# Another order for the opening stretch of a masked attention kernel

**Trace summary.** The page is one execution under the profiler, slowest core; times in us unless marked ns, Lnnn a source line. Parts: engine busy times, 40 slices in busy tenths (PEclk is TensorE's granted clock), DMA queues, the critical chain, the costliest instruction groups (busy, mean ns, idle before and its releaser), DMA issues.

```text
span 767.9 us, 14202 instructions
## 1 busy us (share of the span) xinstructions
PE 735.0 (96%) x5076; PEld 515.0 (67%) x5076; DVE 519.8 (68%) x1265; ACT 515.7 (67%) x663; POOL 419.2 (55%) x286
## 2 busy tenths in 40 slices
PE   4777999999999999999999999999999999999988
PEld 3445756667766767667677777676777777676767
DVE  4574557689675866768576767667675757676764
ACT  4874477776577675867667676767676776857680
POOL 1469229878655465635465464645455554644582
PEclk8799999999999999999999999999999999999999
DMA  9991237886989797877979698779888796978797
GB/s 273 195 165 47 69 68 166 153 174 137 178 159 195 149 176 156 159 163 173 176 148 199 124 209 149 172 142 181 169 157 173 145 211 133 183 144 165 124 209 135
DMA packets 355575, 122.90 MB, mean 160 GB/s; under 512 B 312624, under 2 KB 355504, under 8 KB 355504
## 3 DMA queue, kind: packets, MB, share of 16 engines
q1 hardware_dynamic: 355504, 121.99, 78.6%
HBM read 39.72 MB, written 4.19 MB: 57 GB/s over the span
## 4 chain that ended last, share of the span: by engine, by line
PE 85%; ACT 4%; DMA 3%; POOL 2%; DVE 2%; issue 1%; SPq 1%; ACTq 0%; DVEq 0%; POOLq 0%
PE ps_u L804 13%; PE ps_u L808 13%; PE ps_u L806 13%; PE ps_x L705 7%; PE ps_x L706 7%; PE ps_x L707 7%; PE ps_v L707 3%; PE ps_v L706 3%; PE ps_v L705 3%; PE ps_q L684 3%; PE ps_q L823 3%; PE ps_w L706 2%; PE ps_w L707 2%; PE ps_w L705 2%; ACT p_base L514 2%
## 5 line engine op out<-in xcount | busy, mean ns | idle before, releaser
L454 POOL TENSOR_TENSOR p_base<-s,p_base 128x1024 f16<-128x1024 f32 x108 | 231.9, 2147 | 252.7 <-ACT p_base L591 252.6
L804 PE MATMUL ps_u<-v_rows,pT_base 128*128 128x256 f16 x968 | 263.9, 273 | 0.0
L806 PE MATMUL ps_u<-v_rows,pT_base 128*128 128x256 f16 x968 | 263.9, 273 | 0.0
L808 PE MATMUL ps_u<-v_rows,pT_base 128*128 128x256 f16 x968 | 263.9, 273 | 0.0
L562 ACT ACTIVATE bias<-adj,big 128x1024 f32<-128x1024 uint8 x128 | 157.9, 1238 | 143.8 <-DVE bmax L1023 129.8
L591 ACT ACTIVATE p_base<-s 128x1024 f16<-128x1024 f32 x122 | 128.7, 1055 | 47.9 <-DMA pT_base<-p_base 45.5
L575 ACT ACTIVATE s<-s,negm,invc 128x1024 f32<-128x1024 f32 x128 | 157.0, 1226 | 5.1 <-DVE negm L1079 5.1
L1023 DVE CUSTOM_DVE_ANT_0 s<-ps_x,bias 128x512 f32<-128x512 f32 x128 | 88.2, 689 | 66.4 <-PE ps_x L707 61.3
L804 PEld LDWEIGHTS ps_u<-v_rows,pT_base 128*128 128x128 f16 x968 | 94.7, 98 | 52.4 <-DMA pT_base<-p_base 0.3
L806 PEld LDWEIGHTS ps_u<-v_rows,pT_base 128*128 128x128 f16 x968 | 94.7, 98 | 52.2
L808 PEld LDWEIGHTS ps_u<-v_rows,pT_base 128*128 128x128 f16 x968 | 94.7, 98 | 11.0
(11 more groups left out here) (164 smaller groups left out, 1204.4 us busy)
## 6 DMA issues: line engine op xcount, KB each, us to landing
adj<-adj SPq DMA_DIRECT2D x64, 256.0 KB, 3.4
s<-x SPq DMA_DIRECT2D x8, 512.0 KB, 5.5
mxT_f<-mxT SPq DMA_DIRECT2D x16, 256.0 KB, 3.5
mxT_q<-mxT SPq DMA_DIRECT2D x15, 256.0 KB, 3.7
xm<-x SPq DMA_DIRECT2D x15, 256.0 KB, 3.4
xm<-mx SPq DMA_DIRECT2D x15, 256.0 KB, 4.0
out<-t_sb SPq DMA_DIRECT2D x15, 256.0 KB, 3.3
pT_base<-p_base SPq DMA_TRANSPOSE x120, 4.6
```

The lines of the kernel that those rows point to most:

```text
L454: nc.gpsimd.tensor_tensor(p_rows(u)[:, 1], s32[:, p % NS, u % 2], p_rows(u)[:, 0], ALU.subtract).then_inc(s_plo, 1)
L804: nc.tensor.matmul(acc, turn[:, 0, j], v_rows[:, kc, 0:D], start=opens, stop=False, skip_group_check=True)
L806: nc.tensor.matmul(acc, turn[:, 0, j], v_rows[:, kc, D:2 * D], start=False, stop=False, skip_group_check=True)
L808: done = nc.tensor.matmul(acc, turn[:, 1, j], v_rows[:, kc, 0:D], start=False, stop=end, skip_group_check=True)
```

**Starting point.**

| what | before |
|---|---|
| time, median of 3 | 771.67 us (769.77 to 771.7) |
| profiled execution: its own time, its span | 769.76 us, 767.9 us |
| TensorE matmul busy in the span | 735.0 us (96%) |
| VectorE, ScalarE, GpSimd busy | 519.8, 515.7, 419.2 us |
| mean granted TensorE clock | 0.984 of full speed |
| TensorE busy in 0 to 10, 10 to 20, 20 to 30 us | 3.81, 5.42, 7.54 us |

**Task.**

```python
def reference(x, adj, L0_gnn_masked_x, L0_gnn_Wlq, L0_gnn_Wlk, L0_gnn_Wlv, ...):
    h = jnp.maximum(_layernorm(x, axis=-1), 0.0)        # x: 4096 x 256, float32
    return x + _L0_gnn_ref(adj, h, masked_x, Wlq, Wlk, Wlv, blv, Wgq, Wgk, Wgv, bgv, Wes, Wev, bev)

def _L0_gnn_ref(adj_matrix, x, masked_x, ...):          # weights 256 x 256, adj 4096 x 4096 bool
    x_bar = jnp.mean(x, axis=0, keepdims=True)
    lQ = masked_x @ Wlq;  lK = x @ Wlk;  lV = x @ Wlv + blv
    gQ = masked_x @ Wgq;  gK = x_bar @ Wgk;  gV = x_bar @ Wgv + bgv
    es = masked_x @ Wes;  eV = masked_x @ Wev + bev
    local_scores = jnp.where(adj_matrix, lQ @ lK.T * scale, -1e9)
    global_scores = gQ @ gK.T * scale
    max_score = max(row max of local_scores, global_scores, es)
    le, ge, ee = exp(local_scores - max_score), exp(global_scores - max_score), exp(es - max_score)
    denom = jnp.sum(le, axis=-1, keepdims=True) + ge + ee
    res = le / denom @ lV + ge / denom * gV + ee / denom * eV
    return jnp.maximum(res, masked_x)
```

**Modification.** Loads are issued in another order, and the first x group in two halves. Groups 0 and 1 are split and transposed by halves; the low half of group 0 is taken on VectorE. The first pair's q rows are written in halves straight from PSUM, the second pair's are projected at once into another bank and kept in `f32q`. The work on the value weights comes early, value products start after key group 1 and are spread over the groups, and each is drained one group later. The product of the global weights comes at group 5 and no longer before the first scores. Nine products of ones by ones (128x128, float32) run before the first weight product, and eleven after the norm product; nothing reads them. Semaphore counts follow. The diff, cut:

```diff
-        V_AT = {5: (0,), 6: (1, 2), 7: (3, 4), 8: (5, 6, 7), 9: tuple(range(8, 16))}
+        V_AT = {2: (0,), 3: (1, 2), 4: (3,), 5: (4, 5), 6: (6,), 7: (7, 8), 8: (9,), 9: tuple(range(10, 16))}
+
+        BIAS_AT = {1: (0,), 2: (1,), 3: (2,), 4: (3,), 5: (4,), 6: (5,), 7: (6,)}
+        OUT_AT = {2: (0,), 3: (1,), 4: (2,), 5: (3,), 6: (4,)}
+        X_AT = {0: (4,), 1: (5,), 2: (6,), 3: (7,)}
+        Q1_AT = 7
+        WARM = 9
+        WARM_2 = 11
+        VLAG = 1
+        G_AT = 5
+        G_COPY = 7
+        V_G = max(n for n in range(sum(len(V_AT.get(b, ())) for b in range(G_AT + 1))) if n % 3 == 0)
+
...
+                if g == 0:
+                    sp.dma_start(xg[:, 0, 0:2], x_groups[0][:, 0:2]).then_inc(s_x0_half, 16)
+                    return
...
+                if g < 2:
+                    for i in range(2):
+                        sp.wait_ge(s_hlo, 2 * g + i + 1)
+                        k = g * CPB + 2 * i
+                        sp.dma_start_transpose(hT[:, k:k + 2].rearrange("p k c q -> p (k c) q"),
+                                               h_rows[:, k:k + 2].rearrange("p k d -> p (k d)")).then_inc(s_hT[g], 16)
+                    return
+                sp.wait_ge(s_hhi, rows_done(g))
+                sp.wait_ge(s_hlo, rows_done(g))
...
+            load_x(0)
             sp.dma_start(wq_t, cols(WlqT)).then_inc(s_wqk, 16)
             sp.dma_start(wk_t, cols(WlkT)).then_inc(s_wqk, 16)
-            load_x(0)
+            sp.dma_start(xg[:, 0, 2:4], x_groups[0][:, 2:4]).then_inc(s_x[0], 16)
             load_mxT_q(0)
             load_x(1)
+            load_mxT_q(1)
+            sp.dma_start(wlv_sb, cols(Wlv)).then_inc(s_wlv, 16)
             load_x(2)
             load_adj(0)
             load_x(3)
-            sp.dma_start(wlv_sb, cols(Wlv)).then_inc(s_wlv, 16)
-            load_mxT_q(1)
-            for dst, src in ((wgq_t, WgqT), (wgk_t, WgkT)):
-                sp.dma_start(dst, cols(src)).then_inc(s_wg, 16)
             for g in range(NB):
-                if g + XG < NB:
-                    load_x(g + XG)
-                if g == 1:
+                transpose_h(g)
+                if g == 0:
                     transpose_q(0)
-                transpose_h(g)
-                if g == 2:
+                    load_adj(1)
+                for k in X_AT.get(g, ()):
+                    load_x(k)
+                if g == 4:
+                    for dst, src in ((wgq_t, WgqT), (wgk_t, WgkT)):
+                        sp.dma_start(dst, cols(src)).then_inc(s_wg, 16)
+                if g == 5:
                     sp.dma_start(wgv_sb, cols(Wgv)).then_inc(s_wgv, 16)
                     with nc.allow_non_contiguous_dma(reason="a column of 256 words"):
                         sp.dma_start(mge[:, :, D + 1:D + 2], cols(Wes)).then_inc(s_wgv, 16)
-                    load_adj(1)
-                if g == 4:
-                    load_adj(2)
-                if g == 5:
+                if g in (3, 5):
+                    load_adj(g // 2 + 1)
+                if g == 6:
                     sp.dma_start(wev_sb[:, :, :], cols(Wev)).then_inc(s_wev, 16)
                     for dst, src in ((blv_b, blv), (bev_b, bev), (bgv_b, bgv)):
                         sp.dma_start(dst[:, :], src.partition_broadcast(P)).then_inc(s_bc, 16)
             transpose_q(1)
-            load_adj(3)
             load_adj(4)
             load_mxT_q(2)
...
+                    for i in range(2):
+                        pool.wait_ge(s_hhi, 2 * g + i + 1)
+                        k = g * CPB + 2 * i
+                        nc.gpsimd.tensor_tensor(h_rows[:, k:k + 2, D:2 * D], h32[:, g % 2, 2 * i:2 * i + 2],
+                                                h_rows[:, k:k + 2, 0:D], ALU.subtract).then_inc(s_hlo, 1)
+                    return
+                pool.wait_ge(s_hhi, rows_done(g))
...
+                    act.wait_ge(s_hlo, rows_done(g - 2))
                 for j in range(CPB):
                     nc.scalar.activation(h32[:, g % 2, j], xg[:, b, j], ACT.Relu, bias=nb_h[:, b, j:j + 1],
                                          scale=rs_h[:, b, j:j + 1]).then_inc(s_h, 1)
+                    if g < 2 and j % 2:
+                        h_high_half(g, j // 2)
+
+            def h_high_half(g, i):
+                act.wait_ge(s_h, CPB * g + 2 * i + 2)
+                k = g * CPB + 2 * i
+                nc.scalar.activation(h_rows[:, k:k + 2, 0:D], h32[:, g, 2 * i:2 * i + 2], ACT.Copy
+                                     ).then_inc(s_hhi, 1)
+
+            def q_high_first():
+                act.wait_ge(s_cq, 1)
+                for t, at in ((0, A11), (1, A21)):
+                    nc.scalar.activation(q4[:, 0, at:at + 2], ps_q[:, t, 0:D].rearrange("p (c d) -> p c d", c=DC),
+                                         ACT.Copy, scale=cq[:, 0, t:t + 1]).then_inc(s_qf, 1)
+
+            def q_keep():
+
+                act.wait_ge(s_q, 2)
+                nc.scalar.activation(f32q[:, 0:4].rearrange("p (t c) d -> p t c d", t=2)[:, ::-1],
+                                     ps_u[:, 0].rearrange("p (t c d) -> p t c d", t=2, c=DC), ACT.Copy
+                                     ).then_inc(s_qf, 1)
...
+                if g == 0:
+                    q_high_first()
                 if g + 1 < NB:
                     h_deviation(g + 1)
-                h_high(g)
                 if g == 0:
-                    q_scale(0)
-                    q_high(0)
-                if g == 1:
+                    q_keep()
                     act.wait_ge(s_wlv, 16)
                     nc.scalar.activation(w_sq, wlv_sb, ACT.Square).then_inc(s_wsq, 1)
-                if g in (2, 3, 4):
-                    mask_bias(g - 2)
-                if g == 4:
+                if g >= 2:
+                    h_high(g)
+                if g == 1:
                     act.wait_ge(s_wnorm, 1)
                     nc.scalar.activation(w_norm, w_sq[:, 0], ACT.Sqrt).then_inc(s_wnorm, 1)
+                if g == 2:
+                    act.wait_ge(s_ws, DC)
+                    nc.scalar.activation(w_hl[:, 0], w_sq, ACT.Copy, scale=W_SCALE / 2).then_inc(s_whi, 1)
+                if g == G_COPY:
                     act.wait_ge(s_mps, 2)
                     nc.scalar.activation(g_sb.rearrange("p c d -> p (c d)"), ps_pro, ACT.Copy,
                                          scale=SCALE).then_inc(s_m, 1)
-                if g in (6, 7):
-                    mask_bias(g - 3)
-                if g == 6:
-                    act.wait_ge(s_ws, DC)
-                    nc.scalar.activation(w_hl[:, 0], w_sq, ACT.Copy, scale=W_SCALE / 2).then_inc(s_whi, 1)
-            q_scale(1)
-            q_high(1)
-            mask_bias(5)
-            for n in V_AT[5]:
-                v_high(n)
-            mask_bias(6)
+                for u in BIAS_AT.get(g, ()):
+                    mask_bias(u)
+                if g == Q1_AT:
+                    q_scale(1)
+                    q_high(1)
+                for n in V_AT.get(g - VLAG, ()):
+                    v_high(n)
             mask_bias(7)
-            for n in V_AT[6]:
...
                     pe.wait_ge(s_qT[n % 2], ring(n, 2))
                 if n == 0:
                     k = 2 * g + b
-                    pe.wait_ge(s_hT[k], 16)
+                    pe.wait_ge(s_hT[k], hT_full(k))
                 bank, free, full = {(0, 0): (ps_w[:, :], s_o11, s_p2), (0, 1): (ps_v[:, :], s_o12, s_p3),
                                     (1, 0): (ps_x[:, 1], s_o21, s_p4), (1, 1): (ps_x[:, 0], s_o22, s_p7)}[t, b]
...
+                    pe.wait_ge(s_qf, 2 * (n + 4) + 1)
                 if n >= 1:
                     pe.wait_ge(s_c2, 2 * n)
                 for t in range(2):
...
             def v_product(n):
                 if n == 0:
                     pe.wait_ge(s_wlo, 1)
+                if n == V_G + 3:
                     pe.wait_ge(s_m, 2)
-                if n == 1:
-                    pe.wait_ge(s_qf, 4)
...
             def mean_columns(g):
-                pe.wait_ge(s_hhi, g + 1)
-                pe.wait_ge(s_hlo, g + 1)
...
                                                 right[:, c], start=c == 0, stop=c == DC - 1)
                 last.then_inc(s_mps, 1)
 
+            def keep_busy(count):
+
+                for _ in range(count):
+                    nc.tensor.matmul(ps_w[:, 0:P], ones32[:, :], ones32[:, :], start=True, stop=True)
+
+            pe.wait_ge(s_const, 2)
+            keep_busy(WARM)
             pe.wait_ge(s_wqk, 32)
             weight_product(wq_t, wk_t)
-            pe.wait_ge(s_const, 2)
             for b in range(NB):
                 if b == 0:
                     pe.wait_ge(s_m, 1)
                     project(0, D)
-                    pe.wait_ge(s_wg, 32)
-                    weight_product(wgk_t, wgq_t)
+                    project(1, D)
                     pe.wait_ge(s_wsq, 1)
                     for c in range(DC):
```

(197 more changed lines are left out.)

**After the run.** The edit saved 1.5% of the run time.

| | before | after |
|---|---|---|
| time, median | 771.68 us (769.77 to 772.09) | 758.04 us (757.56 to 759.62) |
| ratio, 95% interval | | 0.985 (0.9832 to 0.9867) |
| profiled execution: time, span | 769.76, 767.9 us | 759.62, 757.8 us |
| idle of TensorE in the span (span less busy) | 32.9 us | 21.9 us |

What follows compares the result with a forecast made beforehand. TensorE works about 735 of 768 us, so only its idle or half-clock time can be saved: 5.2 + 3.0 + 2 - 2 = 8.2 us, plus 0.5 us of opening waits, giving 763.0 us, range 756.0 to 770.5 us.

Steps and rivals of the forecast that it cites:

- Direction, and the place of the gain: Opening stretch, roughly first 80 us: faster by work taken from behind group 6's first use, expected little earlier than 56.76 us.
- Four products fewer behind that point, 5.2 us: Behind group 6's first use: nine value products left, four fewer, at 1.31 us each, saving about 5.2 us.
- The 3.0 us wait for low rows goes: TensorE's 3.0 us wait for a value product's low rows should go, since each product's rows are drained one group later.
- The clock, 2 us: In the opening, warm-up products and denser work save eight or so differences between 0.63 and 0.39 us score matmuls, some 2 us.
- Two microseconds lost to the moved global product, more drains and an adjacency load ahead of the last keys: Opening key groups: moved global weight product, more drains on a full ScalarE and one more adjacency load cost about 2 us.
- the way to a slower kernel: Value drains and earlier adjacency loads delay each remaining key group 1.5 us, giving about 775 us; chance of slower 0.13.

**Why the prediction was right, and where its sum was not.**

The main cause of the measured 13.6 us: ScalarE no longer waits for adjacency loads that stood behind transposes in the issuing queue, and four value products are done in TensorE's idle time ahead of key group 6. Each part was measured. With only three adjacency loads issued earlier, the old kernel went from 769.26 to 764.7 us (ratio 0.9941). With all of the change but value products late again, it took 765.61 us (ratio 0.9936), nearly the same ratio; with these products early too, 758.04 us (0.985). So the products' place is worth 0.86%, some 6.6 us, and everything beside it 0.6%, about what the three loads are worth alone. That the loads are all of this second part fits the numbers and isn't shown: the halved groups and the early work on the value weights were never put back alone. An earlier start of the first scores isn't the cause: without products of ones they started 3.0 us later, with the global product first again 3.8 us later, and the times were 757.92 and 758.3 us.

- *Direction, and the place of the gain.* Faster was forecast, by work taken from behind group 6, whose first use was to stay near 56.76 us, as the DMA engines were fully taken in 50 to 60 us. It came at 56.60 us, and the gain lies behind it, but the time agrees by luck. The keys could land earlier: group 6 was first used at 55.01 us with only the adjacency loads issued earlier on the old kernel, at 53.85 us with the value products late again, and with ten more products of ones at 54.51 us without any wait. In the new kernel it was TensorE's own added work that lasted until 56.60 us.
- *Four products fewer behind that point, 5.2 us.* Held in the trace (4 x 1.31 us of the 9.34 us saved there); with the products put back the kernel lost 7.6 us in the medians, 6.6 us by the ratios, since waits for keys and for drains came with them.
- *The 3.0 us wait for low rows goes.* It went, but the reason given, that each product is drained one group later, wasn't needed. With the old order of drains and only the adjacency loads issued earlier it went too: ScalarE had stood 7.38 us before the mask bias ahead of the drains. And another wait of 2.42 us for low rows stands in period 4, so waits behind group 6 shrank by 2.5 us, not 3.0 and more.
- *The clock, 2 us.* The size came out near by luck. The term was worked out for 20 to 30 us, where a faster matmul only makes the wait for the next keys longer, and for the products of ones, which brought nothing (757.92 us without either set, 758.04 us with both). The 1.5 us that count lie behind group 6: two stretches at the low clock cost some 3.2 us there before, one cost some 1.7 us after. The Trainium skill gives, in "TensorE: Matmul & The Clock Gate", section "Wait — 56ns, not 53.3ns?", 426.7 ns and 215.7 ns from start to start for 512 columns at 1.2 and 2.4 GHz; the trace agrees, with 0.43 and 0.22 us.
- *Two microseconds lost to the moved global product, more drains and an adjacency load ahead of the last keys.* This is the step that failed. The global product costs nothing in either place (758.3 us with it first again). ScalarE, called full, was busy 7.69 us in 20 to 30 us after the change and no longer 10.00; what the added drains cost was not measured by itself. And the earlier adjacency loads, booked as a cost and named as the way to a slower kernel, are a gain: 4.6 us on the old kernel. With them put back, the new kernel takes 771.41 us and the whole gain is gone, though there ScalarE waits longer for them than it did before, 19.5 us. The profile before had shown it: ScalarE waited 10.0 us for adjacency, in two waits, and the chain of waits ran through the loads issued at 30.45 and 57.56 us; in 50 to 60 us, where the DMA engines looked fully taken, ScalarE was busy only 3.14 us.

So the forecast of 763.0 us named the stretch where the time is saved and missed about 5 us of it. The traces account for 10.1 us; 3.5 us more lie between the medians. The traced execution of before was the fastest of its four, that of after the slowest of its four, so this part is the spread of executions, and nothing here explains it further.

**What to carry to other kernels.**

Where one queue issues all DMAs in order, ask of every load what the issues ahead of it wait for: a load that needs nothing can arrive late because it stands behind a transpose that does. Look at the waits of the engines that feed TensorE before booking an earlier load as a cost of bandwidth. In an opening stretch where TensorE waits for data, it can pay to move later work into the gaps, as it did here; an earlier first matmul, a higher clock ahead of a wait and a product moved out of the way brought nothing here, because a wait for keys stood behind them.

**What the runs showed of the hardware.**

The idle time ahead of a group went with the clock of what followed it. After 3.95 us of idle time the twelve scores of group 1 took 0.63 us apiece and started 0.43 us apart, with a granted clock of 0.56 in 27 to 34 us; with ten more products of ones in that idle time, of which 1.68 us was left, they took 0.38 to 0.39 us, with a granted clock of 1.00. The length of the idle time alone doesn't tell the level: in period 4 a value product behind 2.19 us of idle time took 1.48 us in the kernel without products of ones, and one behind 2.20 us took 2.62 us in the kernel with ten more. Of what the ten more products of ones brought, only about 1.4 us showed in the medians, within the spread, though the traced execution reached its first product of probabilities and values 3.4 us earlier (96.34 against 99.70 us).

The same instructions in the same order can meet either level in the opening. With the change as it is, the first projection took 2.00 us; with later adjacency loads, which come behind it, it took 3.78 us in the traced execution, where the idle time before the first weight product was 2.04 us and not 1.43 us. The first scores then started at 22.50 and not 20.04 us. Single traces of an opening can differ by this much.
